# Attention probabilities transposed on VectorE in 32x32 blocks, with a DMA swap, in place of TensorE

## The diff under test

The transposes of p leave TensorE, and `pt_ps` and its copies go. GpSimd copies the exponentials (not normalised) of a quad into `p_swap`. Four DMAs per two quads, issued by SyncE, overwrite the off-diagonal 32x32 blocks of each 64x64 block with each other. VectorE then transposes each 32x32 block of `p_swap`, from 64 partitions at a time, straight into `diag_t`. `ev` gets a column of ones beside v, so that column 128 of `att_ps` holds the row sums; VectorE takes their reciprocal, and the addition of r becomes four operations (a tile each) that also multiply by it. `attend` comes two steps later than before, and the order of the work within a step changes on all engines.

```diff
--- before.py
+++ after.py
...
     Q = P // S
-    XT_RING, EV_RING = 4, 4
+    XT_RING, EV_RING = 4, 8
+    W = 2 * P + 1
 
...
         mv_lo = sb("mv_lo", [P, 2, T, W3], fp32r)
-        ev = sb("ev", [P, EV_RING, T, 2 * P])
+        ev = sb("ev", [P, EV_RING, T, W])
         scores = sb("scores", [P, 2, T, M])
         shifted = sb("shifted", [P, 2, T, M])
-        probs = sb("probs", [P, 2, T, M])
+        probs = sb("probs", [P, 2, C, T, M])
+        p_swap = sb("p_swap", [P, 2, C, T, M])
         row_max = sb("row_max", [P, 2, T, 1])
-        row_sum = sb("row_sum", [P, 2, T, 1])
         row_inv = sb("row_inv", [P, 2, T, 1])
-        p_norm = sb("p_norm", [P, 2, T, M])
         diag_t = sb("diag_t", [P, 2, T, P])
...
         prod = ps("prod", [P, T, 512])
-        pt_ps = ps("pt_ps", [P, 512])
-        att_ps = ps("att_ps", [P, 512])
+        att_ps = ps("att_ps", [P, T, 256])
 
...
         exp_ready = sem("exp_ready")
-        sum_ready = sem("sum_ready")
+        copied = sem("copied")
+        swapped = [sem(f"swapped_{s}") for s in range(2)]
+        pt_ready = sem("pt_ready")
         inv_ready = sem("inv_ready")
-        p_ready = sem("p_ready")
-        pt_ready = sem("pt_ready")
-        pt0_copied = sem("pt0_copied")
-        pt1_copied = sem("pt1_copied")
         att_ready = sem("att_ready")
...
 
+            def swap(r):
+
+                s = r // C % 2
+                for b in range(2):
+                    for a in range(2):
+                        to, of = b * M + a * S, b * M + (1 - a) * S
+                        sp.dma_start(p_swap[to:to + S, s, :, :, (1 - a) * S:(2 - a) * S]
+                                     .rearrange("p c t j -> p (c t) j"),
+                                     probs[of:of + S, s, :, :, a * S:(a + 1) * S].rearrange("p c t j -> p (c t) j"))\
+                          .then_inc(swapped[s], 16)
+
             def step(i, k, r):
                 if r % C == 0:
+                    if exists(i) and exists(i + U):
+                        reload(k * SLOTS + r // C, i, r // C)
                     j, kj, rj = at(i, k, r, -6)
...
                         store(kj * SLOTS + rj // C, j, rj // C)
-                    if exists(i) and exists(i + U):
-                        reload(k * SLOTS + r // C, i, r // C)
+                elif exists(i - 3):
+                    sp.wait_ge(copied, i - 1)
+                    swap((r - 3) % U)
 
...
 
-            def transpose_p(j, r):
-                pe.wait_ge(p_ready, j + 1)
-                if past(j, 1):
-                    pe.wait_ge(pt0_copied, j * 2)
-                    pe.wait_ge(pt1_copied, j * 2)
-                for h in range(2):
-                    last = pe.transpose(pt_ps[:, h * P:(h + 1) * P],
-                                        p_norm[:, r % 2, 2 * h:2 * h + 2].rearrange("p a b -> p (a b)"), ident[:])
-                last.then_inc(pt_ready, 1)
-
             def attend(j, r):
-                pe.wait_ge(pt0_copied, j * 2 + 2)
-                pe.wait_ge(pt1_copied, j * 2 + 2)
+                pe.wait_ge(pt_ready, j * 2 + 2)
                 if past(j, 1):
...
                 for t in range(T):
-                    last = pe.matmul(att_ps[:, t * D:(t + 1) * D], diag_t[:, r % 2, t],
-                                     ev[:, r % EV_RING, t, P:2 * P], start=True, stop=True)
+                    last = pe.matmul(att_ps[:, t, 0:D + 1], diag_t[:, r % 2, t],
+                                     ev[:, r % EV_RING, t, P:W], start=True, stop=True)
                 last.then_inc(att_ready, 1)
...
             def step(i, k, r):
-                if exists(i - 3):
-                    transpose_p(i - 3, (r - 3) % U)
                 if exists(i + 1):
                     project_t(i + 1, (r + 1) % U)
+                if exists(i - 5):
+                    attend(i - 5, (r - 5) % U)
                 if exists(i):
...
                     product(i, r, 1)
-                if exists(i - 3):
-                    attend(i - 3, (r - 3) % U)
-
-            run(pe, step, -1, QUADS + 3)
+
+            run(pe, step, -1, QUADS + 5)
 
...
             act.wait_ge(zeros_ready, 2)
-            act.activation(probs[:, 0, 0, 0:1], diag_t[:, 0, 0, 0:1], ACT.Exp)
+            act.activation(probs[:, 0, 0, 0, 0:1], diag_t[:, 0, 0, 0:1], ACT.Exp)
             act.wait_ge(w_t_ready, 1)
...
                     act.wait_ge(y_added, j - EV_RING + 1)
-                act.copy(ev[:, r % EV_RING, 2 * pair:2 * pair + 2],
+                act.copy(ev[:, r % EV_RING, 2 * pair:2 * pair + 2, 0:2 * P],
                          prod[:, 2 * pair:2 * pair + 2, RC:W3]).then_inc(prod_copied, 1)
...
                 act.wait_ge(shift_ready, j + 1)
-                if past(j, 2):
-                    act.wait_ge(p_ready, j - 1)
-                act.activation(probs[:, r % 2], shifted[:, r % 2], ACT.Exp).then_inc(exp_ready, 1)
-
-            def copy_pt(j, r):
-                act.wait_ge(pt_ready, j + 1)
-                if past(j, 2):
-                    act.wait_ge(att_ready, j - 1)
-                for b in range(2):
-                    rows = slice(b * M, (b + 1) * M)
-                    act.copy(diag_t[rows, r % 2, 0:T:2, rows],
-                             pt_ps[0:M, 0:2 * P].rearrange("p (h c) -> p h c", h=2)[:, :, rows])\
-                       .then_inc(pt0_copied, 1)
+                if past(j, 4):
+                    act.wait_ge(pt_ready, (j - 3) * 2)
+                act.activation(probs[:, r // C % 2, r % C], shifted[:, r % 2], ACT.Exp).then_inc(exp_ready, 1)
 
...
             def step(i, k, r):
-                if exists(i - 3):
-                    copy_pt(i - 3, (r - 3) % U)
+                if exists(i - 1):
+                    copy_scores(i - 1, (r - 1) % U)
                 if exists(i + 1):
                     round_t(i + 1, (r + 1) % U)
-                if exists(i - 4):
-                    rectify(*at(i, k, r, -4))
+                if exists(i - 1):
+                    copy_prod(i - 1, (r - 1) % U, 1)
+                    exponentials(i - 1, (r - 1) % U)
                 if exists(i):
                     copy_prod(i, r, 0)
-                    copy_scores(i, r)
-                    copy_prod(i, r, 1)
-                if exists(i - 1):
-                    exponentials(i - 1, (r - 1) % U)
-
-            run(act, step, -1, QUADS + 4)
+                if exists(i - 5):
+                    rectify(*at(i, k, r, -5))
+
+            run(act, step, -1, QUADS + 5)
 
...
 
-            def sums(j, r):
-                dve.wait_ge(exp_ready, j + 1)
-                dve.tensor_reduce(row_sum[:, r % 2], probs[:, r % 2], AX.X, ALU.add).then_inc(sum_ready, 1)
-
-            def inverses(j, r):
-                dve.wait_ge(sum_ready, j + 1)
-                if past(j, 2):
-                    dve.wait_ge(p_ready, j - 1)
-                dve.reciprocal(row_inv[:, r % 2], row_sum[:, r % 2]).then_inc(inv_ready, 1)
-
-            def copy_pt(j, r):
-                dve.wait_ge(pt_ready, j + 1)
+            def transpose_p(j, k, r):
+                dve.wait_ge(swapped[r // C % 2], (k * 2 + r // (2 * C) + 1) * 64)
                 if past(j, 2):
...
                     rows = slice(b * M, (b + 1) * M)
-                    dve.tensor_copy(diag_t[rows, r % 2, 1:T:2, rows],
-                                    pt_ps[M:2 * M, 0:2 * P].rearrange("p (h c) -> p h c", h=2)[:, :, rows])\
-                       .then_inc(pt1_copied, 1)
+                    dve.transpose(diag_t[rows, r % 2, :, rows], p_swap[rows, r // C % 2, r % C]).then_inc(pt_ready, 1)
+
+            def inverses(j, r):
+                dve.wait_ge(att_ready, j + 1)
+                dve.reciprocal(row_inv[:, r % 2], att_ps[:, :, D:D + 1]).then_inc(inv_ready, 1)
 
             def add_residual(j, r):
-                dve.wait_ge(att_ready, j + 1)
+                dve.wait_ge(inv_ready, j + 1)
                 if past(j, 2):
                     dve.wait_ge(y_ready, j - 1)
-                dve.tensor_tensor(y_pre[:, r % 2], att_ps[:].rearrange("p (t d) -> p t d", t=T),
-                                  ev[:, r % EV_RING, :, 0:P], ALU.add).then_inc(y_added, 1)
+                for t in range(T):
+                    last = dve.scalar_tensor_tensor(y_pre[:, r % 2, t], att_ps[:, t, 0:D], row_inv[:, r % 2, t],
+                                                    ev[:, r % EV_RING, t, 0:P], ALU.mult, ALU.add)
+                last.then_inc(y_added, 1)
 
             def step(i, k, r):
-                if exists(i - 3):
-                    copy_pt(i - 3, (r - 3) % U)
-                if exists(i - 2):
-                    sums(i - 2, (r - 2) % U)
-                    inverses(i - 2, (r - 2) % U)
+                if exists(i + 3):
+                    transpose_x(*at(i, k, r, 3))
+                if exists(i - 1):
+                    maximum(i - 1, (r - 1) % U)
                 if exists(i + 1):
                     rest_of_t(i + 1, (r + 1) % U)
-                if exists(i + 3):
```

(80 more changed lines are left out.)

## The computation

```python
q, k, v, r = (einsum('bmd,de->bme', x, W) for W in (Wq, Wk, Wv, Wr))
scores = einsum('bme,bne->bmn', q, k)
alphas = softmax(scores, axis=2)
new_e = einsum('bmn,bne->bme', alphas, v)
return relu(r + new_e)
```

## The kernel as it stood

| what | value |
|---|---|
| time, median of 3 runs | 1031.83 us (1031.34 to 1032.43) |
| the profiled execution: time, span | 1030.67 us, 1028.9 us |
| busy: PE (matmul) | 1009.3 us, 98% |
| busy: ACT (ScalarE) | 950.7 us, 92% |
| busy: DVE (VectorE) | 895.2 us, 87% |
| busy: POOL (GpSimd) | 778.9 us, 76% |
| the DMA queue that carries x and the output | 665,888 packets, 66.1% of 16 engines' span |
| from one L194 matmul to that of the next quad, near 500 us | 499.59 to 503.50 us: 3.91 us |

### One profiled run, no edit

The page is one execution under the profiler, slowest core; times in us unless marked ns, Lnnn a source line. Parts: engine busy times, 40 slices in busy tenths (PEclk is TensorE's granted clock), DMA queues, the critical chain, the costliest instruction groups (busy, mean ns, idle before and its releaser), DMA issues.

```text
span 1028.9 us, 27153 instructions
## 1 busy us (share of the span) xinstructions
PE 1009.3 (98%) x6404; PEld 971.5 (94%) x6404; DVE 895.2 (87%) x2053; ACT 950.7 (92%) x2308; POOL 778.9 (76%) x1031
## 2 busy tenths in 40 slices
PE   5999999999999999999999999999999999999996
PEld 4999999999999999999999999999999999999995
DVE  4888888888888888888888888888888888888886
ACT  3899999999999999999999999999999999999996
POOL 4777777777777777777777777777777777777773
PEclk9999999999999999999999999999999999999999
DMA  8567766766766676677667667766766776676642
GB/s 133 104 125 148 138 124 136 142 130 128 143 135 124 139 140 129 127 142 138 122 140 138 129 125 146 136 123 140 137 130 128 143 136 122 138 141 128 130 96 82
DMA packets 666193, 134.72 MB, mean 131 GB/s; under 512 B 534592, under 2 KB 666176, under 8 KB 666176
## 3 DMA queue, kind: packets, MB, share of 16 engines
q1 hardware_dynamic: 665888, 134.39, 66.1%
q10 hardware_dynamic: 288, 0.13, 0.0%
HBM read 67.37 MB, written 67.11 MB: 131 GB/s over the span
## 4 chain that ended last, share of the span: by engine, by line
PE 92%; issue 2%; DVE 2%; POOL 2%; ACT 2%; DMA 0%; POOLq 0%; SPq 0%; ACTq 0%; DVEq 0%
PE att_ps L232 21%; PE prod L213 17%; PE prod L211 16%; PE prod L212 16%; PE t_ps L194 6%; PE t_ps L195 5%; PE t_ps L196 5%; PE pt_ps L222 5%; POOL shifted L419 1%; DVE xt L345 1%; ACT mv_hi L264 1%; ACT diag_t L294 1%; DVE row_max L349 0%; POOL xt_lo L412 0%; DVE mv_lo L337 0%
## 5 line engine op out<-in xcount | busy, mean ns | idle before, releaser
L412 POOL TENSOR_TENSOR xt_lo<-xt,xt_hi 128x512 fp32r<-128x512 f32 x256 | 331.3, 1294 | 20.5
L213 PE MATMUL prod<-mv_hi,xt_lo 128*128 128x384 f32 x1024 | 346.8, 339 | 0.0
L211 PE MATMUL prod<-mv_hi,xt_hi 128*128 128x384 f32 x1024 | 345.6, 337 | 0.5 <-ACT scores L280 0.5
L212 PE MATMUL prod<-mv_lo,xt_hi 128*128 128x384 f32 x1024 | 344.4, 336 | 0.0
L419 POOL TENSOR_TENSOR shifted<-scores,row_max 128x256 f32<-128x256 f32 x256 | 157.0, 613 | 205.2 <-DVE row_max L349 205.0
L271 ACT COPY ev<-prod 128x512 f32<-128x512 f32 x512 | 298.3, 583 | 7.9 <-PE prod L213 1.7
L232 PE MATMUL att_ps<-ev,diag_t 128*128 128x128 f32 x2048 | 269.5, 274 | 3.3 <-DVE diag_t L367 2.3
L232 PEld LDWEIGHTS att_ps<-ev,diag_t 128*128 128x128 f32 x2048 | 264.6, 191 | 4.0 <-ACT diag_t L294 4.0
L375 DVE TENSOR_TENSOR y_pre<-att_ps,ev 128x512 f32<-128x512 f32 x256 | 176.8, 691 | 50.5 <-PE att_ps L232 43.3
L337 DVE TENSOR_TENSOR mv_lo<-t_ps,mv_hi 128x512 fp32r<-128x512 f32 x256 | 177.1, 692 | 37.2 <-ACT mv_hi L264 26.8
L211 PEld LDWEIGHTS prod<-mv_hi,xt_hi 128*128 128x128 f32 x1024 | 192.8, 188 | 12.9 <-issue 1.5
(11 more groups left out here) (29 smaller groups left out, 893.7 us busy)
## 6 DMA issues: line engine op xcount, KB each, us to landing
x_in<-in_r_x_dram SPq DMA_DIRECT2D x512, 128.0 KB, 3.3
out_dram<-y_out SPq DMA_DIRECT2D x128, 512.0 KB, 3.4
w_in<-in_L_rec_Wr_dram ACTq DMA_DIRECT2D x1, 64.0 KB, 2.1
w_in<-in_L_rec_Wq_dram SPq DMA_DIRECT2D x1, 64.0 KB, 2.3
w_in<-in_L_rec_Wv_dram ACTq DMA_DIRECT2D x1, 64.0 KB, 2.2
w_in<-in_L_rec_Wk_dram SPq DMA_DIRECT2D x1, 64.0 KB, 2.3
```

The lines of the kernel that those rows point to most:

```text
L211: pe.matmul(o, xh, mv_hi[:, r % 2, t], start=True, stop=False)
L212: pe.matmul(o, xh, mv_lo[:, r % 2, t], start=False, stop=False)
L213: last = pe.matmul(o, xl, mv_hi[:, r % 2, t], start=False, stop=True)
L412: pool.tensor_tensor(xt_lo[:, r % XT_RING], xt[:, r % 2], xt_hi[:, r % XT_RING], ALU.subtract).then_inc(xt_lo_ready, 1)
```

## Timing with the edit

New time over old: 1.0098, so slower.

| kernel | time | ratio to before | 95% interval |
|---|---|---|---|
| before | 1031.97 us median of 4 | | |
| after | 1041.98 us median of 4 (1041.56 to 1042.50) | 1.0098 | 1.0080 to 1.0115 |

The change makes the kernel about 10 us slower. The profiled span went from 1028.9 to 1040.5 us. The first projection matmul (`t_ps`, the L194 of before and the L205 of after) starts at 9.93 us before and 10.27 us after, the last one at 1008.39 and 1009.06 us. So the 255 steady quads take 998.5 us before and 998.8 us after: nothing was won or lost there, 3.92 us a quad in the mean on either side. From the last projection to the end of the span it is 20.5 us before (1028.9 - 1008.39) and 31.4 us after (1040.5 - 1009.06). Nearly the whole loss is in the end.

What follows compares the result with a forecast made beforehand. The prediction took VectorE to become the bound at 3.95 us a quad: 256 x 3.95 = 1011, plus 28 us of ramps, 4 for the longer tail and 2 from span to time, 1045 us, between 995 and 1080 us.

Steps and rivals of the forecast that it cites:

- TensorE's saving: TensorE, each quad: without the transposes of p, taken alone, the quad falls from 3.91 us to some 3.71 us.
- VectorE's sum: VectorE, each quad after the change: operations total 4.00 us, taken as 3.95 us with overlap and a few short waits.
- VectorE becomes the bound: Steady quads: VectorE sets the pace at 3.95 us a quad and TensorE waits for it.
- ScalarE loses work and stays below: Steady quads: ScalarE, like GpSimd, loses work and does not become the bound; no size given.
- The end: Tail of the kernel: the swap's added DMA packets mostly hide but lengthen the end, by 4 us.
- The case against: Steady quads: VectorE overlaps down to about 3.7 us, TensorE's 0.20 us a quad is won, about 985 us; faster had chance 0.28.

## Afterwards

### Why the time was right and the bound was not

The forecast was 1045 us in a range of 995 to 1080 us, slower; measured were 1041.98 us against 1031.97 us, 1.0% slower (ratio 1.0098, 1.0080 to 1.0115). The main cause: the end of the kernel, from the last projection on, became 10.9 us longer (20.5 to 31.4 us), and nothing was won against it, because the steady quad stayed at 3.92 us: a round trip between VectorE and ScalarE hides the 0.24 us that TensorE saves. The forecast had spread the loss the other way, about 10 us from VectorE as the bound (256 x 0.04) and 4 us from the end.

- **TensorE's saving.** Forecast: removing the transposes of p takes the quad from 3.91 to 3.71 us if nothing else binds. That was right. With the four scaled additions and the reciprocal of a quad replaced by one plain addition, the kernel ran with TensorE's weight loads as dense as before at 3.67 us a quad and took 973.11 us.

- **VectorE's sum.** Forecast: 4.00 us of operations, less 0.15 us of overlap, with a few short waits 3.95 us a quad. The sizes were near: the half-height transposes took 435 ns (436 forecast), the four additions of a quad 1.13 us (1.18 forecast). The overlap was larger than allowed for: VectorE is busy for 37.65 of 40 us, which at 3.92 us a quad is 3.69 us, not 3.85.

- **"VectorE becomes the bound."** This step failed. VectorE's work doesn't set the period: with one of the two transposes of p left out, VectorE was busy for 33.30 us of 40 rather than 37.65, and the quad stayed at 3.92 us (1039.25 us in all). The period is a round trip made by program order: VectorE's additions, 1.16 us until ScalarE's relu starts; relu 0.54 until the score copies start; score copies 0.76 until `mv_hi`; `mv_hi` 0.62 until VectorE's `mv_lo`; `mv_lo` 0.60 until the reciprocal; reciprocal 0.21 until the next additions. The sum is 3.89 us. With nothing but the relu's place on ScalarE moved to a step later (and the store after it; the later store, with the additions and transposes swapped in the last steps, left the quad at 3.93 us) the quad fell to 3.76 us and the time to 1003.91 us, 2.7% below the kernel before the change. VectorE was then busy for 38.89 of 40 us: its own work, with the gaps between its operations, allows about 3.76 us a quad. That is what the forecast's 3.95 us stands against, so the term was 0.19 us too large, and the round trip, at 3.89 to 3.98 us, lies just above what VectorE needs.

- **"ScalarE loses work and stays below."** It did lose work (busy for 37.98 of 40 us before, 34.01 after), but its place in the order put the relu between two pieces of VectorE's work. The sum of each engine's operations can't show that; following who waits for whom around one period can.

- **The end.** Forecast: 4 us longer. Measured: 20.5 us from the last projection to the end before, 31.4 us after. The forecast gave the longer end to the DMA swap, but from 1014 us on VectorE waits only for TensorE's `attend` (8.1 us) and ScalarE's score copies (1.2 us), never for the swap. From the last projection on there are seven rounds of `attend` in place of five, since it comes two steps later, and from the first to the last of them it takes 22.8 us in place of 11.4. Most of them are a chain of attend, reciprocal, four additions and two transposes, 3.4 us long against less than 2.8 us before, and 4.3 us once TensorE's clock has fallen. With the transposes put ahead of the additions in the last steps, and the store out of the swap's way, the last rounds were 3.6 us long and the time was 1040.70 us, no clear change; how much of the end is due to depth alone wasn't tried.

- **The case against.** The forecast's other side was that VectorE falls to about 3.7 us and TensorE's saving is won, 985 us. VectorE's work was in fact near that, 3.69 us busy, and with the relu out of the way 0.16 of the 0.24 us a quad came, and the time fell to 1003.91 us. That the forecast came near the time was luck, because two terms missed in opposite ways: 256 x 3.95 = 1011 us for the steady part was some 8 us too much (256 x 3.92 = 1003.5), and 4 us for the end was 7 us too little.

### What to carry to other kernels

Before an engine's summed work is taken as the new bound, walk once around the period in program order: an operation at the end of one engine's step that waits for a second engine, ahead of work which that second engine needs next, closes a loop, and the loop can be longer than any engine's work. Such an operation (here a relu of 0.63 us) is best moved to where nothing urgent stands behind it. Steps by which a pipeline is deepened come back at its end as further rounds, each as long as its chain of waits: here two more, in an end where rounds took 3.4 to 4.3 us.

### What the runs showed of the hardware

- TensorE's clock fell in the end of the changed kernel. From 1017 to 1022 us the granted clock was 1.00 and matmuls were busy for 2.34 of 5 us; from 1024 to 1037 us it was 0.50, the 1.2 GHz level, with matmuls busy for 6.27 of 13 us and idle for 2.25 us ahead of each round. The eight matmuls of `attend` took 2.09 us there against 1.16 us at the 2.4 GHz level; three such rounds make 2.8 us of the longer end. In the end of the kernel before, matmuls were busy for 3.16 us from 1017 to 1022 us, and the granted clock from 1015 to 1025 us stayed at 1.00.
- Short VectorE operations in a row cost less than their means say: four additions with a mean of 345 ns took 1.13 us together, not 1.38. "Perfetto Trace Analysis" of the Trainium skill (section Optimizing Scalar/DVE Operations) says that the write-acknowledgement half of an operation's data-access overhead overlaps with the next one, and that grouping into larger operations can help a saturated engine. The trace agrees that neighbours overlap, but doesn't show which part of them does. The one addition of 128x512 in their place, which leaves the multiplication out, took 0.68 us.
